# Router ahead of the shared expert, one program part from the mixture of experts to the next layer

### What does this kernel compute?

```python
x = x + _L0_attn_ref(_layernorm(x), ...)
x = x + _L0_xattn_ref(_layernorm(x), ctx_1024, ctx_1024, ...)   # 4 heads, masked decays exp(a - running max), normed per head
h = _layernorm(x)                                               # mixture of experts: 8 experts, 2 per token, hidden 512
logits = relu(h @ Wr1 + br1) @ Wr2 + br2
# softmax; w1, w2: softmax over the two highest gates, of experts e1, e2
x = x + silu(h @ Ws1 + bs1) @ Ws2 + bs2 \
      + sum(w_k * (silu(h @ We1[e_k] + be1[e_k]) @ We2[e_k] + be2[e_k]) for k in (1, 2))
x = x + _L1_attn_ref(_layernorm(x), ...)                        # retention
x = x + _L1_xattn_ref(...)
x = x + _L1_ffn_ref(...)
```

### What was edited?

The router's matmuls go ahead of most of the shared expert's, and the masks of the cross attention ahead of the roots. The layer norm of the first chunks moves into the loop of the cross attention. The scattered rows carry no weight any more; each expert's output gets its bias (and the shared one) from a table in SBUF, and the weights are applied where the rows are added to X. That, and the retention, now stand in the same program part as layer 0: the semaphores are cleared by GpSimd in the middle of the expert tiles, and the sums go chunk by chunk ahead of each chunk's norm. The memsets of the stacked operands of the later attention become 16 DMAs from a small tile. The first load of rows has 3 tiles.

```diff
@@ loads
-                sp.dma_start(b2_rows[0:E, :], f("be2")).then_inc(moe_in, 16)
+                sp.dma_start(b2_wide[:], f("be2").partition_broadcast(P)).then_inc(moe_in, 16)
+                sp.dma_start(bs2_row[:], f("bs2").partition_broadcast(P)).then_inc(moe_in, 16)
...
+                dve.tensor_tensor(b2_wide[:], b2_wide[:], bs2_row[:].unsqueeze(1).broadcast_to([P, E, D]), ALU.add)
@@ GpSimd
-                mask(0)
-                mask(1)
-                mask(2)
-                for b in range(3, B):
-                    root(b - 3)
+                for b in range(4):
                     mask(b)
-                root(B - 3)
+                mask(4)
+                root(0)
+                mask(5)
+                root(1)
+                mask(6)
+                root(2)
                 ln_pool(pool, s3, 0)
+                mask(7)
+                root(3)
+                pool.wait_ge(s2["hrs_ready"], 4)
...
-                pool.wait_ge(s3["route"], W1_STEP)
-                pool.tensor_copy(xr[:, :, D + 1], wgt1[:]).then_inc(s3["row_end"], 1)
-                send(0)
-                pool.wait_ge(s3["sent0"], 16 * NT)
...
-                send(1)
+                for m in range(2 * NN):
+                    scatter(0, m)      # k = m // NN; for k = 1 the row ids are rewritten by halves,
+                                       # each behind the landing of its own half of k = 0
...
+                    if i == CLEAR_TILE:
+                        pool.wait_ge(s2["v_ready"], NCH)
+                        clear(pool, used)
+                        pool.sem_inc(reused, 1)
@@ SyncE
-                for i in range(0, NTI + 1, TLOAD):                # TLOAD = 10
+                for i, (lo, hi) in enumerate(LOADS):              # ((0, 3), (3, 13), (13, 26), (26, 39))
@@ TensorE (from the last values of the cross attention)
-                turn_x(0)
-                turn_num(B - 1)
-                turn_x(1)
+                turn_num(B - 2)
+                turn_x(0)
+                values(B - 1)
                 route_in(0)
-                up(0)
-                turn_x(2)
+                turn_x(1)
+                turn_num(B - 1)
                 route_out(0)
                 route_in(1)
-                up(1)
                 route_out(1)
+                up(0)
+                turn_x(2)
                 route_in(2)
                 turn_x(3)
                 route_out(2)
                 route_in(3)
                 route_out(3)
+                up(1)
                 down(0)
                 up(2)
+                ranks(0)
                 down(1)
-                # the rank matmuls stood here
                 up(3)
                 down(2)
                 down(3)
-                # the four chunks of the bias matmuls stood here
@@ ScalarE
+                routed(3)
+                gate_exp(0)
+                silu(0)
+                silu(1)
+                silu(2)
+                silu(3)
@@ VectorE, in the loop of the cross attention
+                    if b == 5:
+                        stats3(0)
+                    if b == 6:
+                        ln_rows(dve, s3, 0, xr)
+                    if b == 7:
+                        stats3(1)
@@ VectorE, out of a tile
-                    dve.tensor_scalar(y_buf[i % NY][:], PS[:, 4 + i % 2, 0:D], xs[:, i, D + 1:D + 2], None, ALU.mult)
+                    dve.tensor_tensor(y_buf[i % NY]..., PS[:, 4 + i % 2, 0:D]..., b2f[:, ds(block, IC), :], ALU.add)
@@ the end of layer 0
-                for c in range(NCH):
-                    dve.wait_ge(s3[f"y_in{c // 2}"], 32)
-                    xc = X[:, ts(c, TPC), :]
-                    step(dve.tensor_tensor(xc, y_tok[:, ts(c, TPC), 0:D], xc, ALU.add))
-                    step(dve.tensor_tensor(xc, y_tok[:, ts(c, TPC), D:2 * D], xc, ALU.add))
-        with nc.Block() as block:              # the part that clears the semaphores
-        with nc.Block() as block:              # layer 1
@@ layer 1
-                    if c < NST:
-                        pool.memset(q_st[c][:].bitcast(F32), 0.0).then_inc(s5["st_zero"], 1)
-                        pool.memset(k_st[c][:], 1.0).then_inc(s5["st_zero"], 1)
-                act.activation(lam[:], ret_par[:, 0:1], ACT.Sigmoid)    # now in the first layer's attention
+                def take_experts(c):
+                    dve.wait_ge(s4[f"y_in{c}"], 16)
+                    for k in range(2):
+                        for n in range(TPC * c, TPC * c + TPC):
+                            t = dve.scalar_tensor_tensor(X[:, n, :], y_tok[:, n, ts(k, D)], wgt[:, k, n:n + 1], X[:, n, :], ALU.mult, ALU.add)
+                        t.then_inc(s4["y_added"], 1)
+                        dve.wait_ge(s4["y_added"], 2 * c + k + 1)
...
-                    for lag, part in ((0, lambda c: ln_stats(dve, s4, c)), (1, retain), ...
+                    for lag, part in ((0, take_experts), (0, lambda c: ln_stats(dve, s4, c)), (1, retain), ...
```

More of the change, by code:

```diff
@@ L45, in sem, with clear @@
             return held[-1]
+        def clear(pool, ids):
+            for lo in ids:
+                if lo - 1 not in ids:
+                    hi = lo
+                    while hi + 1 in ids:
+                        hi += 1
+                    pool.sem_clear(range(lo, hi + 1))
         PS = ctx.enter_context(nc.psum_tensor("PS", [P, 8, 512], F32))
@@ L527, in _ @@
                 pool.wait_ge(s3["ones_ready"], 2)
-                root(B - 2)
+                root(4)
                 ln_pool(pool, s3, 1)
+                root(5)
+                root(6)
+                root(7)
                 ln_pool(pool, s3, 2)
-                root(B - 1)
                 ln_pool(pool, s3, 3)
@@ new lines, in scatter @@
+                def scatter(g, m):
+                    k, n = m // NN, NN * g + m % NN
+                    if m == 0:
+                        pool.wait_ge(s3["xn_ready"], NN * (g + 1))
+                        pool.wait_ge(s3["route"], TILE_STEP * g + POS_STEP[0])
+                    if k and m % (NN // 2) == 0:
+                        pool.wait_ge(s3[f"sent{g}_{m // (NN // 2) - 2}"], 16 * NN // 2)
+                        row_ids(1, n, n + NN // 2)
+                        pool.wait_ge(s3["route"], TILE_STEP * g + POS_STEP[1])
+                    send(g, k, n)
@@ L756, in down @@
                         pe.wait_ge(s3["x_added"], c - 1)
+                    else:
+                        pe.wait_ge(s3["r1_ready"], NCH)
+                        if c:
+                            pe.wait_ge(s3["route"], 2)
                     pe.wait_ge(s3["hid_ready"], IC * c + IC)
@@ L795, in _ @@
                 down(3)
-                pe.wait_ge(s3["wgt_ready"], 1)
-                for c in range(NCH):
-                    if c:
-                        pe.wait_ge(s3["wgtT_ready"], c)
-                    for j in range(TPC):
-                        t = pe.transpose(PS[0:E + 1, 6, ts(j, P)], wgt[:, c * TPC + j, :], ident[:])
-                    t.then_inc(s3["wgtT_ps"], 1)
-                    pe.wait_ge(s3["wgtT_ready"], c + 1)
-                    if c:
-                        pe.wait_ge(s3["bias_added"], c)
-                    else:
-                        pe.wait_ge(s3["route"], POS_STEP[1])
-                    for j in range(TPC):
-                        t = pe.matmul(PS[:, 7, ts(j, P)], wgtT[:, ts(c * TPC + j, P)], b2_rows[:], start=True, stop=True)
-                    t.then_inc(s3["bias_ps"], 1)
                 for c in range(NCH):
@@ L829, in tile_turn @@
                 def tile_turn(i):
-                    if i % TLOAD == 0:
-                        pe.wait_ge(s3[f"xs_in{i // TLOAD}"], 16)
+                    for n, (lo, _) in enumerate(LOADS):
+                        if i == lo:
+                            pe.wait_ge(s3[f"xs_in{n}"], 16)
                     if i >= 2:
@@ L1201, in _ @@
-                step(dve.tensor_tensor(hit[:], hit[:], pr, ALU.mult))
-                step(dve.tensor_reduce(hi_prio[:], hit[:], axis=AXX, op=ALU.max))
-                step(dve.tensor_tensor(wgt2[:], top2[:], top[:], ALU.subtract))
-                step(dve.tensor_tensor(pick2[:], hit[:], bc(hi_prio), ALU.is_equal))
-                step(dve.tensor_tensor(hot[:], pick1[:], pick2[:], ALU.add))
-                assert steps[0] == HOT_STEP
-                for c in range(2):
-                    add_shared(c)
@@ L1216, in _ @@
-                step(dve.tensor_scalar(pad_t[:], inc[:, :, NT - 1], 1.0 / P, (P / 2 - 0.5) / P, ALU.mult, ALU.add))
-                step(dve.tensor_scalar(pad_t[:], pad_t[:], ROUND, ROUND, ALU.add, ALU.subtract))
-                step(dve.tensor_tensor_scan(end_t[:], ones_e[:], pad_t[:], 0.0, ALU.mult, ALU.add))
-                step(dve.tensor_tensor(beg_t[:], end_t[:], pad_t[:], ALU.subtract))
-                step(dve.scalar_tensor_tensor(inc[:], wide(beg_t), float(P), inc[:], ALU.mult, ALU.add))
@@ L1243, in _ @@
```

(203 more changed lines are left out.)

311 lines of the change are left out of this document (115 added, 196 removed).

### What does the profiler show before the change?

One profiled execution on the slowest core, in us unless ns is written; L12 is line 12 of the kernel. 1 busy time (PEld: TensorE's weight loads), 2 busy tenths in 40 slices (PEclk: granted clock), 3 DMA queues, 4 the chain that ended last, 5 costly groups with the idle time before them and its releaser, 6 DMA issues. The chain is left out here.

```text
span 792.5 us, 10794 instructions
## 1 busy us (share of the span) xinstructions
PE 495.7 (63%) x3522; PEld 344.6 (43%) x3522; DVE 473.5 (60%) x1058; ACT 285.8 (36%) x549; POOL 268.0 (34%) x318
## 2 busy tenths in 40 slices
PE   2389678782656898249995165444878777591007
PEld 2265577651434477239995023311334333240006
DVE  1766998942446453215552587567668783376984
ACT  1234000004544561015563110113556567267544
POOL 1600443451244307724553342452223211006700
PEclk9968998996675897659998587556889999796557
DMA  5650000002250201151113100122222200000001
GB/s 153 125 74 0 1 0 0 0 2 81 89 150 2 106 1 45 47 152 38 36 35 92 41 1 0 31 74 73 71 79 66 76 23 3 0 1 0 0 0 53
DMA packets 42510, 36.14 MB, mean 46 GB/s; under 512 B 5487, under 2 KB 37564, under 8 KB 42460
## 3 DMA queue, kind: packets, MB, share of 16 engines
q1 hardware_dynamic: 39676, 30.62, 14.2%
q0 software_dynamic: 2784, 4.89, 2.0%
HBM read 23.72 MB, written 11.58 MB: 45 GB/s over the span
## 5 line engine op out<-in xcount | busy, mean ns | idle before, releaser
L1888 DVE TENSOR_REDUCE neg_max<-PS 128x4 f32<-128x1024 f32 x64 | 76.5, 1222 | 28.9 <-PE PS L1565 28.2
L1753 ACT ACTIVATE pt<-PS 128x1024 f32<-128x1024 f32 x64 | 65.6, 1025 | 49.6 <-PE PS L1590 49.5
L1000 ACT ACTIVATE hid<-PS,b1T 128x128 f32<-128x128 f32 x156 | 44.7, 368 | 67.3 <-PE PS L841 67.3
L472 POOL TENSOR_TENSOR qs<-state,qT 128x1024 f32<-128x1024 f32 x16 | 38.0, 2387 | 83.8 <-DVE state L1082 67.1
L1082 DVE TENSOR_TENSOR_SCAN state<-rhoT,upd 128x256 f32<-128x256 f32 x64 | 54.8, 916 | 1.2
L561 POOL DMA_INDIRECT y_dram<-hid,xs x39 | 37.6, 965 | 49.9 <-DVE hid L1276 49.9
L638 PE MATMUL PS<-wo_rep,qs 128*128 128x128 f32 x256 | 38.0, 319 | 19.2 <-POOL qs L472 19.2
L305 DVE TENSOR_SCALAR xnw<-X,mv,rstd 128x128 f32<-128x128 f32 x80 | 31.4, 520 | 27.6 <-POOL rstd L337 21.3
L638 PEld LDWEIGHTS PS<-wo_rep,qs 128*128 128x128 f32 x256 | 36.7, 232 | 22.3 <-issue 22.3
L1601 PE MATMUL PS<-pt,v 128*32 128x256 f32 x512 | 43.1, 411 | 1.1 <-ACT avT L1759 0.6
L841 PE MATMUL PS<-hid 128*128 128x128 f32 x312 | 43.6, 285 | 0.0
(11 more groups left out here) (355 smaller groups left out, 1202.0 us busy)
## 6 DMA issues: line engine op xcount, KB each, us to landing
max_bc<-max_dram SPq DMA_DIRECT2D x8, 512.0 KB, 4.0
parts_dram<-qk_parts SPq DMA_DIRECT2D x8, 384.0 KB, 2.8
xs_dram<-pad_rows SPq DMA_DIRECT2D x4, 650.0 KB, 12.4
xs<-xs_dram SPq DMA_DIRECT2D x4, 650.0 KB, 7.3
w2a<-in_L_ffn_We SPq DMA_DIRECT2D x8, 256.0 KB, 5.4
w1a<-in_L_ffn_We SPq DMA_DIRECT2D x1, 2048.0 KB, 9.0
xs<-y_dram SPq DMA_DIRECT2D x4, 512.0 KB, 5.6
q_st<-parts_dram SPq DMA_DIRECT2D x16, 96.0 KB
```

Source lines behind the costliest of these rows:

```text
L472: pool.tensor_tensor(qs[g][:], state[g][:], qT[:, ds(b * T, T)].unsqueeze(1).broadcast_to([P, HALF, T]), ALU.mult).then_inc(s1[f"qs{g}"], 1)
L1000: act.activation(hid2[i % 2][:, k, :], PS[:, i % 2, ts(k, P)], ACT.Silu, bias=b1T[:, ds(now + k, 1)]).then_inc(s3["t_hid"], 1)
L1753: act.activation(pt[n % NPB][:], PS[:, 4:6, :].rearrange("p h (n t) -> p h n t", t=T), ACT.Exp).then_inc(s5["exp_ready"], 1)
L1888: dve.tensor_reduce(neg_max[:, :, :, g].rearrange("p n h -> p h n"), PS[:, ts(f % 2, HG), :].rearrange("p h (n t) -> p h n t", t=T), axis= ...
```

### How long did it take before?

| | |
|---|---|
| time, median of 3 runs | 795.54 us (791.65 to 798.24) |
| profiled execution | 794.71 us, span 792.5 us |
| busy share of the span | PE 63%, DVE 60%, ACT 36%, POOL 34% |
| granted TensorE clock, mean | 0.80 of full |
| cross attention, 195 to 251 us | PE 33.5, DVE 25.3, ACT 28.2, POOL 21.2 us busy of 56.0 |
| end of it and router, 251 to 299 us | PE 41.2, DVE 26.0, ACT 24.4, POOL 13.1 us busy of 48.0 |
| scatters, 299 to 343 us | POOL 31.5, PE 20.5 us busy of 44.0 |
| expert tiles, 348 to 428 us | PE 78.4, ACT 44.7, DVE 37.8 us busy of 80.0 |
| to the next layer, 428 to 445 us | DVE 5.5, PE 0.0 us busy of 17.0 |

### What did the forecast say?

The prediction took the wait for GpSimd's mask, not an engine, to set the cross attention's pace. Its terms summed as 795.5 - 14 - 9.5 - 8.5 + 1 = 764.5 us; it predicted 764 us, range 755 to 776.

### What happened to the run time?

Faster: a run takes 4.3% less time than it did.

The changed kernel takes 758.16 us (median of 4, 757.64 to 763.46) against 793.6 us of the kernel before on the same chip (789.39 to 798.24): ratio 0.957, 95% interval 0.950 to 0.964. The profiled execution took 758.19 us with a span of 756.4 us, 36.1 us less than the span before.

The account below looks back on a forecast made before the run.

Parts of the forecast that it names:

- ScalarE's wait for GpSimd's mask: Cross attention: ScalarE idles 4.51 us per batch element until GpSimd's mask arrives, which sets the period of 8.34 us.
- -14 forecast: Cross attention: with the mask ahead of the root, about 3 us fall away in each of five turns.
- bounded by some 5 to 6 us of matmuls: Cross attention: without the wait for the mask, matmuls bound each turn at some 5 to 6 us.
- -9.5 forecast: Between cross attention and expert tiles: sum of gains along router, positions, scatters and load, -9.5 us.
- its terms of 6, 1.7 and 2: Router to first tile: first scatter gains 6 us, second half of the scatters 1.7, first tile's transpose 2 more.
- The logits were forecast 8 us earlier: Router: its start moves 8 us forward, as the shared expert's matmuls no longer stand between the router's.
- the positions gain only about 3.5 us: Router: rank matmuls stay behind the shared expert's third chunk, so positions gain only about 3.5 us.
- 6 us for the first scatter: Scatters: the first, no longer waiting for the weights, gains 6 us (298.90 before).
- -8.5 forecast: Behind the last tile: barrier, clearing, table load and three quarters of the sums leave the path's 17.4 us, -8.5 us.
- The case that the prediction named for a slower end: Tile loop: half of it at TensorE's low clock would add some 36 us, giving about 800 us.
- within 1 us forecast: Retention, the stage behind the tiles: weighted sums and missing memsets cancel, within 1 us.
- +1 forecast: Start of the kernel: the wide bias load costs 1 us.

### Why was the prediction right, and where its terms were not?

**The main cause is the order of two pieces of work in GpSimd's queue.** The prediction took ScalarE's wait for GpSimd's mask, which stood in GpSimd's queue behind the root of an earlier batch element, as what paced the cross attention. That is shown twice. With only the masks moved ahead of the roots, the kernel before took 777.65 us instead of 797.16, and the section of the cross attention fell from 49.37 to 26.63 us. With only the masks put back, the changed kernel took 782.14 us instead of 758.16, its period per batch element was 8.32 us again (3.96 with the change), and the section took 49.67 us instead of 29.53. So some 20 of the 36 us between the two profiled executions come from this reorder, which needs neither the router, the biases nor the single program part.

**The size of it: -14 forecast, -19.8 measured.** The step that failed is "bounded by some 5 to 6 us of matmuls" for each batch element. TensorE's busy time was 5.3 us per period of 8.34 (20.99 of 33 us), at a mean granted clock of 0.66, in a loop in which it idled a third of the time. Without the wait the granted clock was 1.00, sixteen of the value matmuls took 0.86 us instead of 1.51, and the period became 3.96 us, set by ScalarE (17.5 of 19 us busy). With the masks alone the section gained 22.7 us; the whole change gives 2.9 of them back, 2.3 in the last turn, where GpSimd now takes a layer norm's root ahead of the last mask. The Trainium skill, page "TensorE: Matmul & The Clock Gate", section "Part 1: The HAM clock gate (the "warmup" mystery)", tells of a clock that is halved while the engine is idle and full while it is busy. The trace agrees: 0.66 on the mean where TensorE was busy for 64% of the stretch with waits of 2.7 to 4.2 us, 1.00 where it was busy for 78% of it without them.

**Router to first tile: -9.5 forecast (its terms of 6, 1.7 and 2 add up to 9.7), -2.7 measured.** The shorter wait between the two halves of the scatters and the smaller first load were forecast at 3.7 us together, and this way got 3.9 us shorter. The logits were forecast 8 us earlier and came 3.8 us earlier against the cross attention. The step "the positions gain only about 3.5 us", and with it 6 us for the first scatter, failed: from the logits to the rank totals it took 17.68 us instead of 11.33, so the first scatter came 1.1 us later against the cross attention, not 6 earlier. The prediction saw that the rank matmuls stand behind the shared expert's third chunk. It did not see that the second chunk cannot start before ScalarE has emptied the first, which is now behind the router's exponential, and so idled TensorE for 4.85 us ahead of 12.7 us of matmuls, the first of which ran at a granted clock of 0.50. With the two rank matmuls put ahead of that chunk, the same way took 7.53 us and the first scatter came 9.9 us earlier. Counted from the first decay of the cross attention, the first scatter came after 102.7 us in the kernel before, 80.6 with the masks alone moved, 84.0 with the whole change, and 73.8 with the rank matmuls put first as well. So up to the scatters the router's move ahead of most of the shared expert and the norms' move into the loop bought nothing beyond the masks: they cost 3.4 us while the router's last piece was left behind, and gain 6.8 once it is moved too.

**Behind the tiles: -8.5 forecast, -8.2 measured.** The forecast counted the barrier at the end of the program part, the clearing of the semaphores, ScalarE's table load and three of four chunks of sums. From the first transposed tile to the first norm of layer 1 it took 89.05 us instead of 97.24, with the tiles themselves as long as before: from the first transpose to the end of the last tile's output on VectorE 79.8 us before (348.07 to 427.88), 79.7 us after (328.39 to 408.12). The case that the prediction named for a slower end, half of the tile loop at the low clock, did not come about: the granted clock was 0.96 over the tiles in both.

**The retention, to the later attention's first split: within 1 us forecast, -2.8 measured.** The prediction let the weighted sums and the missing memsets cancel; both were mis-sized. With the memsets put back and the sums kept, this stage took 62.51 us against 58.60 before and 55.84 in the changed kernel: the missing memsets bring 6.7 us, and what is left of the change there, the weighted sums of three of the four chunks above all, costs 3.9. VectorE's norm of four tiles takes 1.1 us alone, and 3.01 and 3.47 us where GpSimd's memsets run beside it. By the Trainium skill, page "SBUF — State Buffer", section "SBUF: two separate sides", VectorE and GpSimd share a pair of ports that one of them holds alone for an instruction in certain forms; the durations agree with that, and no run here isolates the port.

**The start: +1 forecast, +3.2 measured.** The term was the wide load of the second layers' biases. The load of the shared bias row, issued at 24.14 us, counts on the semaphore that TensorE waits on ahead of the context's transposes. Timeline of the kernel before, and then of the changed one:

```profile
21.12 0.32 PE L219 MATMUL PS<-ident,b_raw 36*128 36x36 f32 x1 [5.96 <-DMA b_rows<-in_L_ffn_bs]
```

```profile
29.61 1.23 DVE L274 TENSOR_TENSOR b_wide<-b_wide,bs_row 128x1024 f32<-128x1024 f32 x1 [15.10 <-DMA bs_row<-in_L_ffn_bs]
...
29.63 0.32 PE L236 MATMUL PS<-ident,b_raw 36*128 36x36 f32 x1 [15.57 <-DMA bs_row<-in_L_ffn_bs]
...
30.07 1.02 ACT L252 COPY wo_rep<-PS 128x1024 f32<-128x1024 f32 x1
...
31.03 0.58 ACT L255 COPY ctxT<-PS 128x512 f32<-128x512 f32 x1
```

In the kernel before, the copy to `wo_rep` began at 21.56 and that of the first chunk of `ctxT` at 22.52 us. That the semaphore delays them, and that this delays the first norm, is read from the two traces and wasn't tried alone. The first norm came at 34.15 to 35.08 us in all four traces of kernels with the wide table, and at 31.35 and 32.55 us in the two without.

**What the prediction did not have: -5.5 us behind the retention**, where the change reorders nothing but the filling of the stacked operands. In all four traces of kernels with the rest of the change this section took 282.8 to 283.4 us, with the memsets put back too; it took 288.6 us before and 287.0 with the masks alone moved. Of it, 2 us lie in the first three waits for the stored parts and their load (8.84, 8.14 and 7.52 us before; 8.05, 7.74 and 6.72 after). What causes it stays open.

So the main mechanism was right, but the total of 764 us lay within 6 us of the measured 758.16 in part by luck, since misses cancelled: 5.8 us too little gain for the masks, 6.8 too much for the router's way, 2.8 too little for the retention, 1.9 too little cost up to the first decay, and 5.5 us of gain of which it knew nothing.

### What carries over to other kernels?

Where an in-order queue serves two chains, look at which instruction of the fast chain stands behind one of the slow chain: two lines exchanged brought more than half of this large change. When a chain is moved forward, move it to its last link, and follow what the engine's other work must wait for; here the rank matmuls left behind cost 10 us. Durations of matmuls that were read in a loop paced by a wait need not be those of the loop without it: take them from a stretch at the full granted clock, and name the engine that will set the pace then.

### What was not expected of the hardware?

Two memsets of GpSimd of 0.95 and 1.8 to 1.95 us lengthen VectorE's norm of four tiles beside them by up to 2.4 us (1.1 to 3.47), though the engines have no data in common. In the kernel before, a copy of 128x8 on VectorE is recorded with 6.94 us beside GpSimd's memset of 128x8192 (6.92 us); behind that memset, in the changed kernel, it took 0.17 us. The timeline before, and then after:

```profile
19.82 6.92 POOL L195 MEMSET v<- 128x8192 f32 x1
19.83 6.94 DVE L258 COPY gate_pad<-gate_w 128x8 f32<-128x8 f32 x1 [5.00 <-DMA onorm<-in_L_xattn_outnorm_scale]
```

```profile
30.75 0.17 DVE L277 COPY gate_pad<-gate_w 128x8 f32<-128x8 f32 x1
```

The granted clock rose from 0.66 to 1.00 when a wait on another engine went away, with TensorE busy 64% of the stretch before and 78% after. So the removal of the wait also shortened TensorE's own part, and ScalarE lost almost none of its 4.51 us to the next engine: it idles 0.2 to 0.3 us per element for TensorE now.

The same program part can get either clock: two periods of keys in the first layer's attention took 8.3 us at a granted clock of 0.95 in one trace and 13.4 us at 0.50 in another, of kernels whose instructions are the same up to there.
